# Waiting for one offset half instead of four before the second sampling product, and absolute values on DVE instead of ACT

**Trace summary.** One profiled execution on the slowest core, in us unless ns is written; L12 is line 12 of the kernel. 1 busy time (PEld: TensorE's weight loads), 2 busy tenths in 40 slices (PEclk: granted clock), 3 DMA queues, 4 the chain that ended last, 5 costly groups with the idle time before them and its releaser, 6 DMA issues.

```text
span 83.3 us, 2342 instructions
## 1 busy us (share of the span) xinstructions
PE 74.9 (90%) x980; PEld 59.9 (72%) x980; DVE 44.5 (53%) x136; ACT 38.7 (46%) x100; POOL 1.7 (2%) x9
## 2 busy tenths in 40 slices
PE   4999999999359999999999899999989998989950
PEld 4869988988248885878657788978764686677830
DVE  0177569997259996565435623526366235543120
ACT  4212369198958484794515254250342128244110
POOL 7000000000000000000000000000000000000000
PEclk9999999999995699999999999999999999999999
DMA  1899999100000000000000000000000000000004
GB/s 6 299 295 423 413 386 340 35 0 0 0 0 8 0 4 8 0 12 0 8 0 0 0 0 8 0 0 0 0 0 8 0 0 0 0 0 0 0 19 131
DMA packets 2033, 5.00 MB, mean 60 GB/s; under 512 B 452, under 2 KB 1252, under 8 KB 1892
## 3 DMA queue, kind: packets, MB, share of 16 engines
q1 hardware_dynamic: 1732, 4.36, 14.5%
q10 hardware_dynamic: 288, 0.46, 1.5%
HBM read 4.56 MB, written 0.26 MB: 58 GB/s over the span
## 4 chain that ended last, share of the span: by engine, by line
PE 71%; ACT 12%; DVE 6%; DMA 4%; issue 2%; DVEq 0%
PE bank L817 8%; PE bank L795 8%; PE bank L761 7%; PE bank L917 6%; PE bank L907 5%; PE bank L748 5%; DMA x_in<-in_x 4%; PE bank L945 3%; PE bank L837 3%; PE bank L886 3%; PE bank L925 3%; ACT wts L582 3%; ACT gn_t L574 3%; PE bank L953 2%; ACT hat L563 2%
## 5 line engine op out<-in xcount | busy, mean ns | idle before, releaser
L322 DVE TENSOR_TENSOR hats<-hat 128x576 f32<-128x576 f32 x16 | 11.2, 748 | 0.1
L795 PE MATMUL bank<-table,hats 128*128 128x128 f32 x72 | 10.4, 294 | 0.0
L582 ACT COPY wts<-bank 128x384 f32<-128x384 f32 x24 | 10.1, 491 | 0.6 <-PE bank L795 0.3
L817 PE MATMUL bank<-wts,gn_t 64*32 64x96 f32 x384 | 7.8, 261 | 2.2 <-ACT off_t L569 2.2
L795 PEld LDWEIGHTS bank<-table,hats 128*128 128x128 f32 x72 | 8.5, 150 | 1.2 <-DVE hats L322 0.3
L817 PEld LDWEIGHTS bank<-wts,gn_t 64*32 64x32 f32 x384 | 5.9, 113 | 3.8 <-ACT off_t L569 2.5
L761 PE MATMUL bank<-gn_pad,w_off 128*72 128x128 f32 x72 | 8.6, 273 | 0.0
L761 PEld LDWEIGHTS bank<-gn_pad,w_off 128*72 128x72 f32 x72 | 7.9, 144 | 0.5 <-DVE gn_pad L275 0.5
L588 ACT COPY samp<-bank 96x384 f32<-96x384 f32 x8 | 3.8, 476 | 5.9 <-PE bank L817 5.9
L743 PE MATMUL bank<-warm 128*128 128x256 f32 x14 | 4.9, 527 | 1.1 <-POOL warm L231 1.1
L331 DVE COPY samp<-bank 96x384 f32<-96x384 f32 x8 | 4.4, 549 | 2.3 <-PE bank L817 2.3
(11 more groups left out here) (118 smaller groups left out, 115.2 us busy)
## 6 DMA issues: line engine op xcount, KB each, us to landing
v_d<-in_v_d SPq DMA_DIRECT2D x1, 2048.0 KB, 10.2
q_t<-in_q_t SPq DMA_DIRECT2D x1, 512.0 KB, 5.5
w<-in_w SPq DMA_DIRECT2D x2, 256.0 KB, 8.4
table<-in_table SPq DMA_DIRECT2D x1, 436.5 KB, 5.1
w_off<-in_w_off ACTq DMA_DIRECT2D x1, 324.0 KB
x_in<-in_x SPq DMA_DIRECT2D x2, 128.0 KB, 3.8
table<-in_table SPq DMA_DIRECT2D x1, 172.0 KB, 3.6
gate_w<-in_gate_w SPq DMA_DIRECT2D x1, 128.0 KB, 9.1
```

What stands on the lines that cost most here:

```text
L322: dve.tensor_tensor(hats[:, n % HB, :, h * WP:(h + 1) * WP].rearrange("p k (r q) -> p k r q", r=WR), v[:, :, 0:WR].unsqueeze(3).broadcast_ ...
L582: act.copy(wts[:, n % 2, i * KS * P:(i + 1) * KS * P], ring[i][:, 0:KS * P]).then_inc(s["evac"], 1)
L795: mm = pe.transpose(ring[ky][:, kx * P:(kx + 1) * P], hats[:, n % HB, ky * KS + kx, :], ident)
L817: mm = pe.matmul(smp_ps[(2 * n + h) % 3][ky * C:(ky + 1) * C, 0:KS * P] .rearrange("p (k t) -> p k t", k=KS)[:, :, cols], gn_t[g][rows, ch ...
```

**Old kernel.**

- time, median of 3 runs: 85.15 us (84.97, 85.15, 85.53)
- profiled execution, its own time: 85.11 us
- profiled execution, span from first to last instruction: 83.3 us
- mean granted TensorE clock over the span: 0.978
- PE busy / PEld busy: 74.9 us / 59.9 us
- DVE busy / ACT busy: 44.5 us / 38.7 us

**Task.**

```
y = base_y + dy;  x = base_x + dx
sampled = v00 (1-wy)(1-wx) + v01 (1-wy) wx + v10 wy (1-wx) + v11 wy wx
conv = einsum('bckhw,ock->bohw', sampled, w)
```

**Patch.** Two edits. First, PE's wait ahead of the second sampling product, sample(1), is for one finished offset half instead of all four. (Bank 5, which sample(1) writes, held the turned offsets of half 0.) Second, the absolute values of group 1 are taken by DVE as max(-d, d), a scalar_tensor_tensor (STT) of 128x720 in place ahead of each hat_values(1, h), linked to it; the two `magnitude(1, h)` on ACT go, and with them DVE's wait for "abs" in group 1. It waits for its own distances instead. ACT's list becomes windows(1), keep_offsets(1,0), weights(2), keep_offsets(1,1), sampled(1).

```diff
             def hat_values(g, h):
 
-                i = g * HALVES + h
-                dve.wait_ge(s["abs"], i + 1)
+                if g == 0:
+                    dve.wait_ge(s["abs"], h + 1)
+                else:
+                    dve.wait_ge(s["dist"], 2 * (HALVES + h + 1))
+                    link(dve.scalar_tensor_tensor(out=hat[g][:, h], in0=hat[g][:, h], scalar=-1.0, in1=hat[g][:, h],
+                                                  op0=ALU.mult, op1=ALU.max))
                 dve.tensor_scalar(hat[g][:, h], hat[g][:, h], 1.0, 1.0, ALU.min, ALU.subtract).then_inc(s["hat"], 1)
...
             windows(1)
-            magnitude(1, 0)
             keep_offsets(1, 0)
             weights(2)
-            magnitude(1, 1)
             keep_offsets(1, 1)
...
                 if n == 1:
-                    pe.wait_ge(s["off_done"], G * HALVES)
+                    pe.wait_ge(s["off_done"], 1)
                 if n:
                     pe.wait_ge(s["smp0_done"], n)
```

**Predicted.** PE bounds the kernel, with DVE 0.51 us behind. 2.22 us of stall and 1.53 of slow clock go, 1.89 of waits and some 0.15 of restarts come: 1.71 off 85.11 gives 83.4 us, range 82.5 to 84.7.

**Outcome.** Change in run time: -1.6%.

| | before | after |
|---|---|---|
| median of 18 runs | 85.35 us (84.48 to 86.40) | 83.94 us (83.19 to 84.74) |
| ratio, 95% interval | | 0.9839 (0.9816 to 0.9863) |
| profiled execution, its time / span | 85.11 / 83.3 us | 83.49 / 81.7 us |
| mean granted clock in it | 0.978 | 1.000 |

The change makes the kernel 1.6% faster, 1.37 us by the ratio (1.17 to 1.57). Forecast were 83.4 us, a gain of 1.71. Executions more than 1.5% above the fastest of their kernel count as slow and are left out of every ratio in this document, but not out of the medians, ranges and counts.

What follows compares the result with a forecast made beforehand.

Steps and rivals of the forecast that it cites:

- The STT: DVE's two new 128x720 instructions ahead of hat_values(1, h): 0.90 us each, and everything from largest(0) on 1.09 us earlier.
- The three stops: PE waits for DVE ahead of sample(2), transposes(4) and contract(0): 0.55, 0.43 and 0.91 us.
- The clock: PE's clock stays full through its new waits of 0.55, 0.43 and 0.91 us; before, it fell at 24.97 us.
- The sum: End of contract(0) moves from 32.87 to 31.16, 1.71 us less, and the whole rest moves with it, to 83.4 us.
- The check from PE's side: On PE, 2.22 us of stall and 1.53 of slow clock go, 1.89 of waits and 0.15 of restarts come: 1.71 left.
- The restarts: PE groups take 0.07 us more after a stop, 0.90 against 0.83 for a sample; some 0.15 us in all.
- PE alone: Rival: DVE is not met, so PE's stall and slow clock go whole, 3.75 us, to 81.4 us; chance 0.06.
- The clock once: Rival: PE's clock falls once behind the stop ahead of contract(0), costing 1.53 us, to 84.9 us; chance 0.09.
- back and forth: Rival: from contract(0) on PE's clock falls repeatedly, 1.53 us each, to 86.5 us; chance 0.03.
- The STT dear: Rival: DVE's new instruction takes up to 1.80 us, contract(0) starts at about 31.5, 85.1 us; chance 0.07.
- The thin place at x1_sum: Behind contract(0), where x1_sum needs DVE at about 31.2: 0 to 0.5 us lost, 83.4 to 83.9, within the forecast's spread.
- The branch: Behind contract(0), PE reaches the branch with less queued: 0 to 0.5 us lost, shared with x1_sum, within the forecast's spread.

Runs made afterwards that it cites:

- The two kernels with less work on DVE: Changed kernel with a one-source absolute value on DVE: 83.10 us, 0.9728 to before; changed kernel with sampled(3)'s second-half copy on ACT: 83.34 us, 0.9769.
- The one with the absolute values alone: Changed kernel with sample(1) again waiting for all four offset halves, only the absolute values moved to DVE: 84.24 us, 0.9835 to before.
- the wait alone: Kernel before with only PE's wait ahead of sample(1) cut to one offset half, absolute values still on ACT: 85.32 us, 0.9973 to before.

**Why the prediction was right, point by point.**

*PE's wait and ACT's list.* As forecast: sample(1) straight behind transposes(2), keep_offsets(1,1) done at 22.33 (forecast 22.5), no new wait for it.

*The STT.* 0.90 forecast from the slope of three rows, 0.90 measured; equal times of STT and TENSOR_TENSOR at 128 elements did carry over to 720. From largest(0) to decide DVE's list came 1.09 us earlier, as forecast, once the 0.10 by which the whole trace lies earlier is taken off (largest at 22.98, forecast 23.08). The last copy, sampled(3), ends at 29.46, forecast 29.62.

*The three stops.* Forecast 0.55, 0.43, 0.91; measured 0.60, 0.41, 0.89. That DVE takes over as the bound was the step that made the number: a gain of 1.71 and not 3.75. The two kernels with less work on DVE show it directly: what went from DVE's list came through at contract(0). The one with the absolute values alone shows that the length of PE's stop does not matter beside it.

*The clock.* No fall between 20 and 80 us in two profiles, no mean clock under 0.985 in 24 executions. So three stops of up to 0.9 us in place of one of 2.2 did not bring it down. The rule on short stops that the prediction cites from the Trainium skill, page "TensorE: Matmul & The Clock Gate", section "A second HAM failure mode: psum-queue depth-cycling", is not borne out here: 0 of 24.

*The sum.* 1.71 forecast; 1.71 at contract(0) and 1.66 at the end between the two profiles, but 1.37 in the medians. The step that failed is "the median of the runs, 85.15, is within 0.04 of it and gives 83.44". The median was near the profiled time by a coincidence of two things that cancel. The profile of before showed an execution with the fall; 49 of 80 have none. There, by the one profile of such an execution, DVE is the bound already and the gain is only DVE's own shift: 69.24 - 68.16 = 1.08. With 31 in 80 at 1.66 and the rest at 1.08 the mean is 1.30, beside the 1.37 measured; this is a reckoning from four profiles and not a test. Besides, the three runs behind the 85.15 were a little fast, the median of 18 is 85.35; this makes 0.20 of the 0.5 us by which 83.94 lies above the forecast. The check from PE's side (2.22 and 1.53 go, 1.89 come) holds for that one execution; as a price of the fall 1.53 is too much. DVE's last copy ended only 0.44 ahead of contract(0) as the timeline has it (0.51 by the chain) and had itself waited 0.19 for PE's sample(3); without the fall contract(0) came 0.61 earlier and not 1.53.

*The restarts.* The "0.07 more after a stop (0.90 against 0.83 for a sample)" is no cost of a stop. It is the difference of the two views, as for contract(0) above: in the timeline a sample takes 0.90 straight behind another product too (21.47 above) and 0.88 behind a stop (24.10). In the sum it did no harm, since the end of contract(0) is the same in both views; the 0.15 of restarts in the check from PE's side are that overlap.

*The rivals.* PE alone: out. The clock once, or back and forth: out. The STT dear: out. The thin place at x1_sum: DVE still had 0.33 us there. The branch, which I put into the forecast's spread, does cost something, but only once contract(0) comes earlier (0.17 and 0.24 us).

**What to carry to other kernels.**

The longest wait in the trace of the bounding engine was worth 0.2 us by itself, which is no more than the noise, and nothing beside the other edit; the list of the engine half a microsecond behind it was worth the whole gain. Lay out the second engine's list before pricing a stall, and add up what each moved item meets. And ask of a profile whether it stands for the runs: an equal time can hide two different executions, in which a change is worth different amounts; a few mean clocks of other executions tell that at once.

**What the runs showed of the hardware that was not expected.**

- The same 2.2 us stop of PE was followed by a fall of the clock in 31 of 80 executions and by none in 49. The level is 1.2 GHz (0.50) from 24.97 to 28.38 in the first profile. PE was at work again when it fell: 1.12 us behind the end of the stop there, and 1.34 us behind it in the wait alone (26.38 to 27.72, with a stop of 0.41 us between).
- At the start the clock steps up at a different time in each execution: at 4.49 and 6.60 us in the two profiles of before, at 4.22 and 6.30 in those of the changed kernel. It moved the first offsets by 0.7 us, and the kernel with them. The profile's views print a granted clock of 1.00 ahead of this first step too, where the matmul rows run at half the rate.
- An fp32 matmul is two rows in the profile: 18 of 128x128 were 36 rows and 4.18 us, 0.23 us each at full clock.
- From the flag's end on DVE to the first product behind the branch on PE it took 1.27 and 1.35 us, hidden as long as contract(0) covers it.
